# Loading each adjacency tile of a graph-attention kernel as four column quarters instead of whole rows

## The diff under test

Each adjacency tile is loaded by four transfers in a row on the same queue, each of 1,024 columns of all 128 rows; all four count on the same semaphore, and `read_adj` waits for four times the count. Buffers, order and bytes stay.

```diff
         NA = 3
+        NL = 4
         NB = 3
...
             def load_adj(t):
                 if t >= NA:
                     sp.wait_ge(adj_read, t - NA + 1)
-                sp.dma_start(adjt[t % NA][:], adj_v[t // R, :, t % R, :]).then_inc(adj_loaded[t % NA], 16)
+                for c in range(NL):
+                    cs = slice(c * M // NL, (c + 1) * M // NL)
+                    sp.dma_start(adjt[t % NA][:, cs], adj_v[t // R, :, t % R, cs]).then_inc(adj_loaded[t % NA], 16)
...
             def read_adj(t):
-                act.wait_ge(adj_loaded[t % NA], 16 * (t // NA + 1))
+                act.wait_ge(adj_loaded[t % NA], 16 * NL * (t // NA + 1))
                 if t >= NB:
                     act.wait_ge(searched, t - NB + 1)
```

## What the kernel has to compute

```python
h = relu(layernorm(x))
neib_att = tanh(neigh @ Wn1 + bn1) @ Wn2 + bn2      # 4096 x 32
value    = neigh @ Wv + bv                          # 4096 x 128
x_att    = tanh(h @ Wx1 + bx1) @ Wx2 + bx2          # 4096 x 32
ws = leaky_relu(x_att @ neib_att.T, 0.01)           # 4096 x 4096
ws = softmax(where(adj > 0, ws, -9e15), axis=1)
out = x + concat([h @ Wfx + bfx, ws @ value], axis=1)
```

## The kernel as it stood

| what | value |
|---|---|
| median of 3 runs | 314.61 us (313.47 to 316.01) |
| profiled execution: its own time / its span | 313.41 / 311.7 us |
| busy PE / DVE / ACT / POOL | 77% / 66% / 58% / 62% of the span |
| DMA | 93.85 MB in 17,436 packets, mean 301 GB/s |
| SyncE's queue (q1) | 7,632 packets, 77.84 MB, 63.5% of 16 engines |
| GpSimd's queue (q0) | 7,712 packets, 10.69 MB, 11.3% of 16 engines |
| chain that ended last | POOL 26%, PE 19%, DMA 19%, DVE 13%, issue 13%, ACT 7% |

### One profiled run, no edit

The page is one execution under the profiler, slowest core; times in us unless marked ns, Lnnn a source line. Parts: engine busy times, 40 slices in busy tenths (PEclk is TensorE's granted clock), DMA queues, the critical chain, the costliest instruction groups (busy, mean ns, idle before and its releaser), DMA issues.

```text
span 311.7 us, 4167 instructions
## 1 busy us (share of the span) xinstructions
PE 239.5 (77%) x1222; PEld 167.2 (54%) x1222; DVE 206.1 (66%) x895; ACT 181.1 (58%) x217; POOL 192.9 (62%) x204
## 2 busy tenths in 40 slices
PE   3997674569688998998379889973998698277693
PEld 3994351252436665584257456733673666267652
DVE  3355283825667899689358997694679477946264
ACT  1127565559969697887908788886487740050000
POOL 6365036467666714787877667787774787577700
PEclk9999687655978799599857995997599759555779
DMA  7999899999999999999985999999698322211402
GB/s 283 410 384 408 339 434 412 417 412 404 404 406 413 388 355 415 377 399 384 399 315 198 369 373 354 386 382 367 220 336 306 90 55 76 76 48 41 121 10 77
DMA packets 17436, 93.85 MB, mean 301 GB/s; under 512 B 4480, under 2 KB 6942, under 8 KB 13312
## 3 DMA queue, kind: packets, MB, share of 16 engines
q1 hardware_dynamic: 7632, 77.84, 63.5%
q0 software_dynamic: 7712, 10.69, 11.3%
q10 hardware_dynamic: 2064, 4.99, 4.1%
HBM read 89.12 MB, written 6.82 MB: 308 GB/s over the span
## 4 chain that ended last, share of the span: by engine, by line
POOL 26%; PE 19%; DMA 19%; DVE 13%; issue 13%; ACT 7%; SPq 1%; POOLq 0%; ACTq 0%; DVEq 0%
POOL colsall L462 16%; DMA adjt<-adj 10%; POOL colsall L469 10%; PE psS L595 7%; DMA colsall<-table,xindex 6%; ACT bitsall L781 5%; PE psO L626 3%; PE psW L567 3%; DMA table<-bitsall 2%; PE psO L634 2%; PE psO L644 1%; PE psS L593 1%; PE psE L616 1%; DVE cand L981 1%; DVE cand L959 1%
## 5 line engine op out<-in xcount | busy, mean ns | idle before, releaser
L462 POOL DMA_INDIRECT colsall<-table,index x96 | 101.5, 1058 | 67.3 <-DVE index L1015 40.6
L781 ACT ACTIVATE bitsall<-adjt 128x4096 bf16<-128x4096 int32 x32 | 115.4, 3606 | 10.3 <-DMA adjt<-adj 10.3
L469 POOL DMA_INDIRECT colsall<-table,xindex x64 | 66.7, 1042 | 21.7 <-issue 18.9
L595 PE MATMUL psS<-bitsall,bitdiag 128*128 128x512 bf16 x256 | 80.0, 469 | 0.0
L595 PEld LDWEIGHTS psS<-bitsall,bitdiag 128*128 128x128 bf16 x256 | 26.3, 113 | 43.3 <-issue 28.9
L959 DVE MAX8 cand<-psS 128x8 f32<-128x128 f32 x128 | 28.2, 282 | 21.3 <-PE psS L595 21.3
L1118 DVE SCALAR_TENSOR_TENSOR xall<-colsall,pnorm,xall 128x128 f32<-128x128 f32 x96 | 26.0, 346 | 0.3
L847 ACT ACTIVATE prob<-leak 128x64 f32<-128x64 f32 x8 | 2.0, 256 | 40.4 <-DVE leak L1097 40.4
L616 PE MATMUL psE<-pk,pick 128*128 128x47 f32 x128 | 19.0, 323 | 7.0 <-DVE pick L1032 7.0
L616 PEld LDWEIGHTS psE<-pk,pick 128*128 128x128 f32 x128 | 18.3, 227 | 10.4 <-DVE pick L1032 10.0
L626 PE MATMUL psO<-spread,pickT 128*128 128x13 f32 x64 | 14.3, 369 | 12.2 <-DVE spread L1075 12.2
(11 more groups left out here) (150 smaller groups left out, 376.3 us busy)
## 6 DMA issues: line engine op xcount, KB each, us to landing
adjt<-adj SPq DMA_DIRECT2D x32, 2048.0 KB, 10.0
xall<-x SPq DMA_DIRECT2D x8, 512.0 KB, 12.6
out<-xall SPq DMA_DIRECT2D x8, 512.0 KB
colsall<-neighT ACTq DMA_DIRECT2D x4, 512.0 KB, 7.9
colsall<-neighT SPq DMA_DIRECT2D x4, 512.0 KB, 9.4
colsall<-table,index POOLq DMA_INDIRECT x96, 5.4
colsall<-table,xindex POOLq DMA_INDIRECT x64
table<-bitsall ACTq DMA_DIRECT2D x3, 320.0 KB, 11.6
```

The costliest lines, as they stand in the source:

```text
L462: nc.gpsimd.indirect_dma_start(cols[b][:, r, j, :], None, table[:, :], bass.IndirectOffsetOnAxis(ap=index[g % 2][:, r, j:j + 1], axis=0), ...
L469: nc.gpsimd.indirect_dma_start(cols[b][:, e // CH, J + e % CH, :], None, table[:, :], bass.IndirectOffsetOnAxis(ap=xindex[:, e:e + 1], axi ...
L595: last = nc.tensor.matmul(psS[b][:], bitdiag[:, k, :], bits[c][:, k * CELL:(k + 1) * CELL], start=False, stop=k == NK - 1)
L781: nc.scalar.activation(bits[t % NB], adjt[t % NA][:], ACT.Relu, accum_out=adjsum[:, t:t + 1]).then_inc(adj_read, 1)
```

## Expected

It took the chain as bound not by adjacency bytes but, after the start, by GpSimd issuing gathers and VectorE awaiting them. Store 3 us plus waits 8 us make 11 of 314.6, less 1 to 2: 305 us, range 296 to 313.

## Timing with the edit

New time over old: 0.9879, so faster.

| | before | after |
|---|---|---|
| median | 314.38 us (313.47 to 316.01) | 310.51 us (310.27 to 311.71) |
| profiled execution: its own time / its span | 313.41 / 311.7 us | 311.71 / 310.0 us |
| ratio, with its 95% interval | | 0.9879 (0.983 to 0.9927) |

The medians are of four runs each. The change takes 1.2% off, about 3.8 us (the interval is 2.3 to 5.3 us). Forecast were 9.4 us. The profiled execution of after is the slowest of its four and that of before was a quick one, so the two traces are only 1.7 us apart and their last microseconds should not be read closely. Lines of the kernel after stand 3 further down: the adjacency load is L376, `read_adj` L784, the gathers L465 and L472.

A forecast was written before the change was run, and what follows sets the result against it.

The forecast's parts named there:

- The bytes stay, and rows of 4 KB lose no rate: Adjacency loads: same bytes, 4,100 packets of 16 KB become 16,400 of 4 KB, no rate loss expected; 4 KB rows moved 410 GB/s.
- Queues take turns by packet, so gathers land sooner: Gathers and table stores sharing engines with adjacency loads: if queues alternate by packet, 8 turns fall from 5.1 to 1.3 us.
- 8 us of VectorE's waits: VectorE's three waits for the extra gathers, 11.5 us in all, were to lose about 8 us.
- the 1 to 2 us taken off: Deducted from the 11 us gain: earlier groups ask for their tiles earlier while the engines are already nearly full.
- The table store of 6.18 us gets 3 us shorter, and so the start gains 3 us: At the start, this store holds back the next adjacency load and so the 13.15 us load on the chain; 3 us gained.
- The way to slower: Fixed cost of 20 ns per packet: 12,300 more make 15 us, late tiles, ScalarE waits; about 320 us; slower 0.10.

## Review

### Why the prediction was right in direction and wrong in size

**The main cause.** With short rows in the adjacency's queue, gathers and table stores on the other queues land sooner, and tile 0, the first adjacency tile, lands later. The first is a gain of about 6 us at the gathers and the second a loss of 2 to 3 us at the start; the prediction had both as gains. With the first two tiles left whole and all others in quarters, the kernel took 307.43 us, 7.0 us less than before; tile 0 was read at 22.32 us, and the two waits for extra gathers in the chain that ended last lost 5.9 us. With those two in quarters as well, which is the change, it took 310.51 us, and tile 0 was read at 25.94 us, 3.8 us later than before.

The row length does most of it. A single transfer for each tile with rows cut to 4 KB gave 310.73 us, a first table store of 9.1 us and a wait of VectorE for the extra gathers of 6.4 us, as with the change (310.51, 9.1 and 6.3). Four transfers for each tile with whole rows gave 313.07 us, 14.1 us and 13.8 us, and the kernel before 314.38, 14.4 and 11.5. Only tile 0's lateness has a second part: rows of 4 KB in one transfer made it 2.4 us late, four transfers of whole rows 1.5 us.

**"The bytes stay, and rows of 4 KB lose no rate": nearly right.** SyncE's queue took 205.2 us of the engines in place of 197.9, 3.7% more. It cost little, because ScalarE's waits for tiles after the first one did not grow: all its waits for tiles rose by 2.7 us, and the wait for tile 0 alone by 4.2 us, from 2.3 to 6.5. At the start it did cost about 1 us: in the first 26 us the two queues had moved 9.15 MB, and 9.51 MB before.

**"Queues take turns by packet, so gathers land sooner": right, its size too large.** The prediction reckoned that a gather's 8 turns would shrink from 5.1 to 1.3 us. Measured from the last issue, the two waits in the chain went from 10.10 and 9.46 us to 7.01 and 6.62 us with the first two tiles whole, 3 us each and not nearly 4. The price that was put on it, 8 us of VectorE's waits, was too large as well: they fell by 5.2 us, from 11.5 to 6.3, with the change and by 4.3 us, to 7.2, in that run. That this run's 7.0 us come close to 8 less the 1 to 2 us taken off is in part luck; no run measures the 1 to 2 us. The Trainium skill, page "DMA: Bandwidth & Descriptors", section "Queues, rings and completion order", states that each engine goes round between the queues that have work for it and switches at the end of a packet. The traces agree: while tiles and table stores were both waiting, their queues moved 148 and 150 packets beside rows of 16 KB and 558 and 557 beside rows of 4 KB, and the first table store landed in 14.4 and in 9.1 us.

**"The table store of 6.18 us gets 3 us shorter, and so the start gains 3 us": this step failed.** The store did shrink, to 3.11 us. But turns are not made, they are taken from someone, and here from tile 0's load, which is the first long piece of the chain (18.15 us before). ScalarE works in order: it reads tile 0 before it issues the last three table stores, and GpSimd's gathers wait for all eight stores. So the five stores that landed early were of no use to the chain until the last three, and these came later. After 26 us SyncE's queue had moved 5.41 MB in place of 6.77; of the 1.36 MB that it lacked, 1.00 MB had gone through ScalarE's queue, which is table stores, and the rest to the lower rate. Tile 0 was read at 25.94 us in place of 22.14, the first store behind it ended at 32.99 us in place of 32.26, and the sixth tile (group 1's second) was read at 68.58 us in place of 65.86. A gain of 3 us was counted where the chain was 2.7 us behind, and these 5.7 us are as much as the whole difference between the 9.4 us forecast and the 3.8 us measured. The prediction named that load as the one place where the chain runs over the adjacency, in its first lines, and then asked only who gains from shorter turns.

How much the first two tiles cost by themselves stays open. With only these two in quarters, tile 0 was read as late as with the change (25.96 us), but the sixth tile at 66.16 us, and the kernel took 314.95 us against 314.28, no clear loss. In that trace TensorE's 16 `psE` matmuls ahead of the sixth tile took 1.73 us, and with the first two tiles left whole 2.32 us; before and with the change they took 3.29 us. TensorE's granted clock from 62 to 66 us was 0.77 and 0.73 of full speed in those two runs and 0.50, its lower level of 1.2 GHz, before and with the change. So about 1 us of the 3 us between the change and the kernel with two whole tiles may be TensorE's clock and not the load; one trace of each does not settle it.

**The way to slower**, a fixed cost of 20 ns for each packet and so 15 us of engine time, had the right kind and twice the size: 8.4 ns for each added packet, 7.3 us. It did not hold up ScalarE beyond tile 0: its waits for all other tiles came to 8.0 us before and 6.5 us with the change.

### What to carry to other kernels

Where queues share the engines, the row length of the bulk transfer sets how long a small transfer waits for its turn, as it did here: cut the rows where the chain waits for the small ones. The turns come from the bulk transfer, so look for the stretches where the chain waits for that one, and leave its rows long there: here two tiles of 32 made the difference between 310.51 and 307.43 us. And a shorter transfer on the chain is a gain only if what releases it does not come later by as much.

### What the runs showed of the hardware that was not expected

A transfer of whole rows to 32 neighbouring partitions ran at half speed: 1,209 ns for a packet of 16 KB against 613 ns, 207 GB/s over the span, and 458.94 us for the kernel. The same four transfers with every fourth partition took 613 ns for a packet and 313.07 us. So it is which partitions a transfer names, not how many transfers there are. The Trainium skill, page "SBUF — State Buffer", section "Door 1: The DMA port swizzle", states that a transfer's bandwidth depends on how many of the 16 ports its partitions reach, and has a table by which 32 neighbouring partitions from a multiple of 32 reach 8 of them. By it half the speed is what one would estimate, and the factor of 1,209 / 613 = 1.97 agrees.

Rows of 4 KB are not quite free: the median is 159 ns for a packet, four of them 636 ns, against 613 ns for one of 16 KB.
